# VectorE writes the new retention state ahead of the layer norm's shift

## What was changed

In VectorE's step, `zshift` (minus mean times reciprocal deviation, for chunk m2) stands between `probs` and `state_c`. The change places `state_c` directly behind `probs`, and `zshift` behind `state_c`. The operations, their waits and all other engines' streams stay as they are.

```diff
                     dve.tensor_tensor(by_row[0], ps_s[:, :, 0:2 * P].rearrange("p j (g t) -> p j g t", g=2), by_row[1],
                                       ALU.mult).then_inc(s["probs_done"], 1)
-                if m2.live:
-                    dve.wait_ge(s["zrstd_done"], m2.n + 1)
-                    need(dve, s["x1_done"], m2.n - 1)
-                    dve.scalar_tensor_tensor(zshift[:, m2.par, :], zmean[:, m2.par, 0:1], -1.0, zrstd[:, m2.par, :],
-                                             ALU.mult, ALU.mult).then_inc(s["zshift_done"], 1)
                 if m0.live and m0.c < NC - 1:
 
                     dve.wait_ge(s["u_done"], m0.b * (NC - 1) + m0.c + 1)
...
                     o.then_inc(s["state_c_done"], 1)
-
+                if m2.live:
+                    dve.wait_ge(s["zrstd_done"], m2.n + 1)
+                    need(dve, s["x1_done"], m2.n - 1)
+                    dve.scalar_tensor_tensor(zshift[:, m2.par, :], zmean[:, m2.par, 0:1], -1.0, zrstd[:, m2.par, :],
+                                             ALU.mult, ALU.mult).then_inc(s["zshift_done"], 1)
                 if m3.live:
```

## What the kernel has to compute

```python
q, k, v = split(x @ w_qkv.T); q, k = xpos(q, k)            # 8 heads, 32 and 64 wide
retention = einsum('bhtd,bhsd->bhts', q, k) * scale * dm   # dm: decay ** (t - s), causal
out = einsum('bhts,bhsv->bhtv', retention, v)
normed = (out - mean) / sqrt(var + eps)                    # per head
y = silu(x @ w_gated.T) * normed @ w_proj.T
x1 = layernorm(x + y)                                      # then the experts, and a second layer norm
```

## The kernel as it stood

| | |
|---|---|
| median of 3 runs | 874.9 us |
| the profiled execution's own time | 877.33 us |
| its span in the trace | 875.2 us |
| PE busy | 751.5 us (86%) |
| DVE busy | 555.9 us (64%) |
| POOL busy | 547.8 us (63%) |
| ACT busy | 340.8 us (39%) |
| mean granted TensorE clock | 0.939 of full speed |
| `zshift` L664, DVE | 32 times, 159 / 677 / 690 ns (min / median / max), from 50.9 to 422.0 us |
| `state_c` L676, DVE | 32 times, 265 / 269 / 271 ns, from 37.6 to 388.1 us |
| `state_c` L673, DVE | 8 times, 276 / 279 / 281 ns, from 22.4 to 364.9 us |

### Profiler output for the unedited kernel

The page is one execution under the profiler, slowest core; times in us unless marked ns, Lnnn a source line. Parts: engine busy times, 40 slices in busy tenths (PEclk is TensorE's granted clock), DMA queues, the critical chain, the costliest instruction groups (busy, mean ns, idle before and its releaser), DMA issues. The chain is left out here.

```text
span 875.2 us, 16853 instructions
## 1 busy us (share of the span) xinstructions
PE 751.5 (86%) x5410; PEld 659.7 (75%) x5410; DVE 555.9 (64%) x1385; ACT 340.8 (39%) x703; POOL 547.8 (63%) x638
## 2 busy tenths in 40 slices
PE   4799699989898999996207999999999999999970
PEld 3587588878787887875106999999999999999870
DVE  7367477777777777775234757575757566664461
ACT  4243334444444444442022434343434333344392
POOL 3446466676666667764323676767767676767676
PEclk9799899999999999997557999999999999999985
DMA  7314212222212222210032323435253434322742
GB/s 234 118 35 76 86 49 51 48 48 47 39 47 36 48 48 48 37 32 26 12 91 109 117 53 73 121 49 139 43 134 46 138 48 138 49 46 47 223 191 83
DMA packets 46930, 67.91 MB, mean 78 GB/s; under 512 B 7710, under 2 KB 38174, under 8 KB 44704
## 3 DMA queue, kind: packets, MB, share of 16 engines
q1 hardware_dynamic: 32928, 49.40, 19.4%
q0 software_dynamic: 13952, 17.88, 11.7%
HBM read 45.05 MB, written 22.23 MB: 77 GB/s over the span
## 5 line engine op out<-in xcount | busy, mean ns | idle before, releaser
L936 ACT ACTIVATE hidden<-ps_h,b_all 128x512 f32<-128x512 f32 x128 | 88.0, 687 | 182.7 <-PE ps_h L987 154.0
L985 PE MATMUL ps_out<-w_hi,h_hi 128*128 128x256 f32 x512 | 145.1, 283 | 0.9 <-DVE h_lo L1072 0.9
L987 PE MATMUL ps_out<-w_hi,h_lo 128*128 128x256 f32 x512 | 145.5, 284 | 0.0
L986 PE MATMUL ps_out<-w_lo,h_hi 128*128 128x256 f32 x512 | 145.3, 284 | 0.0
L1219 POOL DMA_INDIRECT acc_rows<-rows_out,acc_at_u x56 | 94.8, 1694 | 46.1 <-POOL rows_out L1216 38.1
L1070 DVE CAST h_hi<-hidden 128x512 fp32r<-128x512 f32 x112 | 54.8, 489 | 105.4 <-ACT hidden L936 104.9
L1072 DVE TENSOR_TENSOR h_lo<-hidden,h_hi 128x512 fp32r<-128x512 f32 x128 | 91.9, 718 | 27.7 <-ACT hidden L936 23.8
L985 PE MATMUL ps_h<-xg_hi,w_hi 128*128 128x512 f32 x256 | 104.4, 408 | 5.1 <-ACT hidden L936 4.4
L1216 POOL TENSOR_SCALAR rows_out<-rows_out,share_u 128x256 f32<-128x256 f32 x56 | 85.7, 1531 | 29.7 <-DVE rows_out L1178 29.7
L985 PEld LDWEIGHTS ps_out<-w_hi,h_hi 128*128 128x128 f32 x512 | 98.2, 192 | 7.2 <-DVE h_lo L1072 1.9
L986 PE MATMUL ps_h<-xg_lo,w_hi 128*128 128x512 f32 x256 | 102.5, 400 | 0.0
(11 more groups left out here) (173 smaller groups left out, 1804.4 us busy)
## 6 DMA issues: line engine op xcount, KB each, us to landing
landing<-in_w1T SPq DMA_DIRECT2D x8, 1024.0 KB, 4.9
landing<-in_w SPq DMA_DIRECT2D x8, 1024.0 KB, 6.9
xt_raw<-in_xT SPq DMA_DIRECT2D x32, 128.0 KB, 5.7
x_tok<-in_xk SPq DMA_DIRECT2D x32, 128.0 KB, 5.6
acc_rows<-x SPq DMA_DIRECT2D x32, 128.0 KB, 1.8
x_rows<-x SPq DMA_DIRECT2D x32, 128.0 KB, 5.3
acc_all<-acc_rows SPq DMA_DIRECT2D x8, 512.0 KB, 8.5
out<-acc_all SPq DMA_DIRECT2D x8, 512.0 KB, 2.6
```

The source lines that it names most:

```text
L936: act.activation(hidden[:, k % 2, :], ps_h[k % 2][:, :], ACT.Relu, bias=bias).then_inc(s["relu_done"], 1)
L985: pe.matmul(out_, a_hi, b_hi, start=first, stop=False, skip_group_check=True)
L986: pe.matmul(out_, a_hi, b_lo, start=False, stop=False, skip_group_check=True)
L987: return pe.matmul(out_, a_lo, b_hi, start=False, stop=last, skip_group_check=True)
```

## Forecast, written ahead of the run

The prediction took the loop through VectorE and GpSimd to bound each step. All of z's wait and about a third of qk's, about 2.8 us of 290, scaled to about 3.5 us, gave 871.5 us (867.5 to 875.5).

## Timing with the edit

New time over old: 0.9896, so faster.

The changed kernel takes 866.94 us (median of 4 runs, 864.62 to 869.17) where the kernel before, beside it, takes 875.1 us: a ratio of 0.9896, 95% interval 0.9877 to 0.9916. It is faster by 8.2 us.

What follows compares the result with a forecast made beforehand.

Steps and rivals of the forecast that it cites:

- the sum: Phase one: all of z's wait plus about a third of qk's, about 2.8 us of 290, scaled to about 3.5 us.
- `zshift` was held for GpSimd's `q_fade`: VectorE, ahead of state_c: zshift lasts 0.69 us against a shortest 159 ns, ending just as q_fade ends.
- `x1` (the layer norm's result) loses nothing: VectorE's new order: zshift still ends near 200.45 in the step shown, so x1 is not delayed.
- a loop through VectorE and GpSimd: Each step: zmean, zvar to srstd on GpSimd, normed, gated, z, next zmean; only waits inside it can shrink.
- the wait of `z` for TensorE: VectorE's z, phase one: 2.1 us in 6 of the 24 steps, all of it taken as gain.
- a third of the wait of `qk` for `rot_b`: Phase one: qk waited 2.3 us for rot_b; about a third goes because state_c moves into zshift's stretch.
- The 8.4 us: TensorE's 11 waits before L429 for state_c to leave ps_o, 100 to 390 us; the rest becomes other TensorE waits.
- the same rate: About 2.8 us of 290 scaled to the some 370 us of the pipeline, giving about 3.5 us.
- The other way out: zshift and router operations meet GpSimd's xt_lo, rot_b about 0.2 us later in 24 steps: about 877 us; slower 0.09.

## Review

### Why the prediction was right on the way and too small in the sum

The main cause of the 8.2 us is that VectorE's 128x1 `zshift` no longer stands, held, between `probs` and `state_c`, so that TensorE gets its accumulator `ps_o` back about 0.7 us earlier in a step (line 429 starts 0.48 us behind the end of `probs` where it was 1.21). Two runs show it. With the new order kept but TensorE's release put back to 1.14 us, the kernel took 875.93 us, no faster than the kernel before on the same chip (873.38); about 2.4 us of that is a cost of this edit alone, at one load. With the old order kept but `zshift` written so that it reads one tensor, the kernel took 867.09 us, a ratio of 0.9922 (0.9904 to 0.994) where the change's is 0.9896 (0.9877 to 0.9916).

- That `zshift` was held for GpSimd's `q_fade` and that `state_c` is not: right. In the old place `zshift` lasted 677 ns in the median, and 214 ns in the form with one tensor. It ended 0.01 to 0.02 us behind `q_fade` in 23 of its 32 instances and as closely behind GpSimd's `xt_lo` in 7; in the two with no GpSimd instruction beside it, it took 159 and 160 ns. `state_c`, which combines the accumulator and one tensor from SBUF, took 265 to 282 ns in all five kernels. The Trainium skill (SBUF — State Buffer, section Who interferes with whom) says that a VectorE instruction with two SBUF inputs contends with a GpSimd instruction that reads SBUF, and one with at most one SBUF input does not, outside the 2-port modes. The trace agrees for the form of `zshift` with two tensors (677 ns beside GpSimd, 159 ns without) and for `state_c` (265 to 282 ns); the other form, whose second value comes as a scalar for each partition, behaved like one with one input (212 to 218 ns).
- That `x1` (the layer norm's result) loses nothing because `zshift` ends with `q_fade` either way: right. In a traced step of a batch's third chunk `zshift` ends 0.02 us behind `q_fade` in the new order.
- That most of TensorE's wait is not gain, because a loop through VectorE and GpSimd runs round each step: right in kind. The release comes 0.7 us earlier and a step with a state gets 0.38 to 0.50 us shorter in two of three cases and 0.14 us in the third.
- That GpSimd works almost without a gap from `zmean` to `srstd`, so that only the wait of `z` for TensorE and a third of the wait of `qk` for `rot_b` can shrink: this step failed. It left out that `svar`, inside GpSimd's stretch, was held back by `ssum`, which waits for the square of the very accumulator that TensorE releases late. That idle time is small, 0.13 and 0.20 us in two steps of four, and 1.5 us in all from 100 to 390 us; the sum put it at nothing. By the sum, 2.8 us of 290 us, a batch of 47 us would have lost 0.45 us: 0.34 us by `z` and 0.12 us by `rot_b`. It lost 1.08 us. Of these, 0.80 us went again when TensorE's release was put back: 0.43 us by `z`, about as forecast, and 0.37 us in GpSimd's stretch, where `svar` waits for `ssum`. The other 0.28 us come with VectorE's order, for the most part by an earlier `rot_b`.
- That TensorE's waits for `state_c` were 8.4 us from 100 to 390 us: half of them. In the first chunk of each batch `state_c` has another line (L673), for which TensorE waited another 8.1 us in 6 times. The 8.4 us stood as a bound in the prediction and not as a term of its sum.
- That the same rate holds over all of the pipeline (3.5 us over some 370 us): failed at its end. In the last three steps of phase one that have both legs, 3.66 us were gained. In two of these steps the whole freed time counts (0.71 and 0.74 us). In the third, TensorE's 16 matmuls of line 429 took 3.36 us before, at a mean granted clock of 0.66 over those 5 us, that is for the most part at the lower of its two levels (1.2 GHz), and 2.02 us after, at 1.00 (2.4 GHz) throughout; with the four matmuls behind them (1.37 and 1.03 us) this is 1.68 us. In both kernels TensorE had stood idle for 1.6 us ahead of them. Why the clock had fallen there in one and not in the other isn't settled. In the other traces these 16 matmuls took 3.58 us (new order, release put back), 2.02 us (old order, one-tensor `zshift`) and 3.54 us (new order, `q_fade` moved ahead). Both times thus occur under either order of VectorE, so these 1.68 us between the two profiled executions aren't shown to come from the change, and may be luck.
- What was gained by about 83 us, 1.65 us, was given back: the load that ends the stall near 85 us let ScalarE go on at 94.25 us before and at 94.65 us after. From there to the next `zvar` the step took 10.80 us before and 11.38 us after: the same 73 matmuls kept TensorE busy for 8.56 us at a mean granted clock of 0.75 and for 9.13 us at 0.71. In the other three traces it was 94.13, 92.88 and 91.67 us, so this moment varies by 3 us and doesn't follow VectorE's order; what sets it stays open. Later steps had to earn the whole of the difference, and the moment at which this load lands is one way in which the changed kernel's runs can spread over 4.5 us; no run tested that.

The forecast of 871.5 us (867.5 to 875.5) thus had the direction and the mechanism of the hold and the release, and a gain of 3.5 us where 8.2 us were measured. In the traces, the steps behind the stall gained 5.84 us in the middle and, without the 1.68 us of the clock, 1.98 us at the end of phase one, 7.8 us together. The other way out, `rot_b` later by 0.2 us and a time of 877 us, did not come: `qk` waited 0.8 us for `rot_b` in all from 100 to 390 us, where it had waited 2.3 us. Its price doesn't follow from its own numbers either: 24 steps of 0.2 us are 4.8 us, and 877 us is 2.1 us above the kernel before.

### What to carry to other kernels

An operation that takes four times its shortest instance and ends each time with another engine's operation, as `zshift` did in 30 of 32 instances, is probably held; look at what stands behind it in its stream, and either move that ahead or rewrite the held operation so that it reads one tensor. Here both gave the same time within 0.05 us a batch. When a wait gets shorter, follow every path from the released engine back to itself, and count also those links that show only 0.1 to 0.2 us of idle time, because in a loop without slack they add up in each turn. How far a release has to come forward is a question of its own: here 0.4 us of 0.7 us did all the work in the middle of phase one. A change on a path that a load cuts off (here near 85 us) earns only behind that load.

### What the runs showed of the hardware

- Writing -mean times reciprocal deviation as a tensor by a per-partition scalar in place of two tensors brought the 128x1 operation from a median of 677 ns to 212 to 218 ns in all 32 instances, 30 of them beside GpSimd's `q_fade` or `xt_lo`. In the two with no GpSimd instruction beside them it took 214 and 215 ns, so it wasn't held at all.
- The hold goes over to other operations: with `q_fade` moved ahead, VectorE's `gated`, two tensors of 128x512, lasted 1.10 us beside it in place of 0.69 us, and `q_fade` itself lasted 1.02 us in the median in place of 0.73 us.
- The same 16 matmuls, behind 1.6 us of idle TensorE, took 3.36 us in one execution, where the granted clock was 0.66 in the mean over 5 us, and 2.02 us in another, where it was 1.00.
